# Column tiles for the value products and row tiles for the scores in a gated cross-attention and mixture-of-experts layer

## The chip, the cores and the metric

The kernel runs on one core of a Trainium2 chip. The metric is the device time of one execution in microseconds. The engines are named as the profile names them: PE is the matrix engine TensorE (PEld its weight loads), DVE is VectorE, ACT is ScalarE, POOL is GpSimd, and SP is the engine that issues most of the transfers.

## The reference

One decoder layer on x of 2 x 1024 tokens of 256 values: gated cross-attention to a context of 154 tokens with 16 heads of 16 values, then a gated feed-forward part with one shared expert and two of eight routed ones. All of it is fp32. Every projection but the router's has a bias.

```python
def reference(x, ctx_1024, mask_BxSxS2_ik1, g_xattn, g_ffn, ...):
    # _L0_xattn_ref(q = layernorm(x), k = v = ctx_1024, ...)
        qp = (q @ Wq.T + bq).reshape(b, t_q, h, d // h).transpose(0, 2, 1, 3)
        kp = (k @ Wk.T + bk).reshape(b, t_kv, h, d // h).transpose(0, 2, 1, 3)
        vp = (v @ Wv.T + bv).reshape(b, t_kv, h, d // h).transpose(0, 2, 1, 3)
        scores = jnp.einsum('bhqd,bhkd->bhqk', qp, kp) / jnp.sqrt(jnp.float32(d))
        scores = jnp.where((attention_mask == 1)[:, None, :, :], -jnp.inf, scores)
        attn = jax.nn.softmax(scores, axis=-1)
        out = jnp.einsum('bhqk,bhkd->bhqd', attn, vp)
    # _moe_forward(layernorm(x), ...): gelu in its tanh form
            shared = new_gelu(xf @ Wfc_s + bfc_s) @ Wproj_s + bproj_s
            probs = jax.nn.softmax(xf @ Wr, axis=-1)
            topk_p, topk_i = jax.lax.top_k(probs, 2)      # then divided by their sum
            routed = sum over e: (new_gelu(xf @ Wfc[e] + bfc[e]) @ Wproj[e] + bproj[e]) * gate[:, e:e + 1]
    x = x + jnp.tanh(g_xattn[0]) * _L0_xattn_ref(...)
    x = x + jnp.tanh(g_ffn[0]) * _L0_ffn_ref(_layernorm(x, axis=-1), ...)
```

## The kernel before, in words

The 2048 tokens are 16 tiles of 128, taken two at a time: eight attention groups. A setup (to about 21 us) loads weights and context and makes keys, values and the first queries. The groups follow, to about 229 us; then the expert stage (shared expert for all tokens, routed experts on sorted blocks), to about 603; then the routed results are added and stored.

Each engine has a program of its own, written by hand; semaphores tie the programs together. There is no scheduler: an engine runs its instructions in the order of its program, and one that waits holds all that stand behind it. A `body(g)` on PE, ACT and DVE lists a group's work.

**A group** has four steps, in the order half 0 tile 0, half 0 tile 1, half 1 tile 0, half 1 tile 1, where a half is eight heads. Before the change each step is three units, `HEADS` of 3, 3 and 2 heads, twelve units in all. Unit u does, in this order:

- `scores(u)` on PE: four matmuls into one bank of PSUM, 128 queries by 462 (or 308) columns, all 128 rows deep. Keys stand in a block form `kb` (a head's 16 rows filled, other heads' rows zero), so that one matmul over all rows gives three heads side by side. Queries and keys are split into two rounded parts, "hi" and "lo" (type fp32r): hi by hi, hi by lo, lo by hi, and a fourth matmul adds the mask.
- `maxima(u)` on DVE reduces the bank to the largest (negated: smallest) value of each head, and `exps(u)` on ACT takes the exponentials, one instruction a head, into `prob`, and frees the bank (`s_free`).
- `turn(u - 3)` on PE transposes the probabilities of three units ago into a bank `turned`, four chunks of 128 columns (two for a step's last unit); `turned_hi` (ACT) rounds it to `pt_hi`, and `turned_lo` (DVE, one unit later) subtracts to `pt_lo` and frees the bank (`t_free`).
- `pv` on PE multiplies the transposed probabilities by the values. Values stand in a block form of ten chunks, `vs` hi and lo, and each chunk takes three matmuls (hi hi, lo hi, hi lo) with 256 columns and 128 output rows: 30 matmuls for each half. The list is cut into pieces (`PV_FIRST`, `PV_SECOND`), which stand in units 0, 2, 6, 7, 8 and behind the group's last.

Between these, at fixed units, stand the rest of the neighbour groups' work: the next group's norm and queries (`y1`, `q_product` in the last unit, whose hi and lo parts ACT and DVE make), the last group's output (`out_turned`, then `group_out` on DVE with the multiplication by `rden`), and the second norm with the router's logits for the group before that (`y2`, `router_logits` in unit 3). On DVE `denominators` makes `rden`.

PSUM's eight banks are three for scores, three for `turned`, one for value products and one, `misc`, for the rest. The value blocks are made through DRAM in the setup and in group 0: SP zeroes two DRAM tensors (hi and lo), writes the values' hi and lo parts as blocks, and loads them (`load_v`) again when the second batch begins.

Of the kernel before, what the change touches and what calls it, by code (L numbers as in the profile page):

```python
# [21 lines left out]
FP32 = mybir.dt.float32  # L22
FP32R = mybir.dt.float32r
# [5 lines left out]
P = 128  # L29
# [12 lines left out]
HEADS = [(0, 3), (3, 3), (6, 2)]  # L42
# [4 lines left out]
NB = len(HEADS)  # L47
# [6 lines left out]
PV_FIRST = {0: (4, 7), 2: (7, 10)}  # L54
PV_SECOND = {6: (0, 4), 7: (4, 7), 8: (7, 10)}
Q_UNIT = UNITS - 1
FC_UNITS = (2, 3, 4, 5)
S_BANKS, T_BANKS = 3, 3
# [24 lines left out]
def build(nc, x, ctx_kv, mask, g_xattn, g_ffn, wq, bq, wk, bk, wv, bv,  # L83
          wfc_s, bfc_s, wproj_s, bproj_s, wr, wfc, bfc, wproj, bproj, out):
    ctx = ExitStack()
    with ctx:
# [5 lines left out]

        def sem(name):
            return ctx.enter_context(nc.semaphore(name))
# [5 lines left out]
        vx = [nc.dram_tensor(f"v_blocks_{n}", [B, HALVES, NCH * P, P], FP32, kind="Internal").ap() for n in ("hi", "lo")]  # L100
# [55 lines left out]
        vs = [att_sb(f"vs_{n}", [P, HALVES, NCH, P], FP32R) for n in ("hi", "lo")]  # L156
# [15 lines left out]
        v_hi = tmp("v_hi", [P, B, D], FP32R)  # L172
        v_lo = tmp("v_lo", [P, B, D], FP32R)
        vr_hi = tmp("vr_hi", [KVR, B, D], FP32R)
        vr_lo = tmp("vr_lo", [KVR, B, D], FP32R)
# [20 lines left out]
        pt_hi = att_sb("pt_hi", [P, HALVES, NCH, GN], FP32R)  # L196
        pt_lo = att_sb("pt_lo", [P, HALVES, NCH, GN], FP32R)
# [51 lines left out]
        s_bank = [ps(f"scores_{i}") for i in range(S_BANKS)]  # L249
# [15 lines left out]
        VX_WRITES = 16 * 4 * HALVES  # L265
# [10 lines left out]
        v_hi_ready = sem("v_hi_ready")  # L276
        v_ready = sem("v_ready")
# [14 lines left out]
        t_hi = sem("t_hi")  # L292
        t_free = sem("t_free")
# [49 lines left out]
        x_bank, y_bank, h_bank = t_bank[0], (pv_bank, t_bank[1]), (*s_bank, t_bank[2])  # L343
# [36 lines left out]
        def _(sp):  # L380
            with nc.allow_non_contiguous_dma(reason="small columns"):
# [15 lines left out]
                def zero_v(b):  # L397
                    for t in vx:
                        for h in range(HALVES):
                            sp.dma_start(t[b, h].rearrange("(p c a) f -> p c (a f)", p=P, a=D // P),  # L400
                                         zeros[:, :].unsqueeze(1).to_broadcast([P, NCH * P // D, D])).then_inc(vx_zero[b], 16)

                def blocks_of_v(b):

                    sp.wait_ge(vx_zero[b], 16 * 2 * HALVES)
                    for t, va, vb in zip(vx, (v_hi, v_lo), (vr_hi, vr_lo)):
                        for hf in range(HALVES):
                            for src, r0, n in ((va, 0, P), (vb, P, KVR)):
# [225 lines left out]
        def _(pe):  # L634
# [90 lines left out]
            def pv(hf, c0, c1):  # L725
# [6 lines left out]
                if c1 == NCH:  # L732
                    last.then_inc(pv_done, 1)
# [852 lines left out]
```

## Time and profile before

| | us |
|---|---|
| three runs: median (least to most) | 622.97 (622.23 to 624.82) |
| the profiled execution: its time, its span | 620.35, 618.6 |
| PE busy | 582.5 (94 %) |
| PEld busy | 563.5 (91 %) |
| DVE busy | 521.4 (84 %) |
| ACT busy | 396.5 (64 %) |
| POOL busy | 157.7 (25 %) |

The mean granted clock of PE is 0.986 of full. The span is what the profile covers, from first to last instruction; an execution's own time is 1.75 us more here. Busy shares are means over stages that differ, so they are read by stage: the first score matmuls of the eight groups start at 20.9, 49.0, 73.4, 98.8, 124.2, 149.8, 175.1 and 200.7 us.

### The profile page before, as it was taken

What the parts mean: (1) busy time and instruction counts of PE and PEld (TensorE: products, weight loads), DVE (VectorE), ACT (ScalarE), POOL (GpSimd) and SP (SyncE); (2) the same over time, 40 slices, a digit from 0 to 9 for tenths busy, and PEclk for the clock granted to TensorE, in tenths of its full rate; (3) what the DMA queues carried; (4) which work ended last, traced back from release to release, by engine and by line L of the source; (5) the groups of instructions that cost most, each with busy time, mean ns of one, the idle gap of its engine ahead of it and who ended that gap; (6) DMA issues with size and microseconds to landing.
All of it is one profiled execution on the core that took longest, in us unless ns stands there. A gap on an engine that the chain in (4) does not pass through costs nothing.

```text
span 618.6 us, 14341 instructions
## 1 busy us (share of the span) xinstructions
PE 582.5 (94%) x4621; PEld 563.5 (91%) x4621; DVE 521.4 (84%) x1160; ACT 396.5 (64%) x1177; POOL 157.7 (25%) x186
## 2 busy tenths in 40 slices
PE   5788999999999988899999999999999999999994
PEld 4578898998988988899999999999999999999993
DVE  3787888788889779894999899899899899899688
ACT  2577787877878874222776776676677677677240
POOL 2211000000000001200344445445455455352100
PEclk9969999999999999899999999999999999999998
DMA  8896000037000111026365666775775775771362
GB/s 230 251 251 167 31 19 19 1 102 226 12 17 1 35 34 36 19 69 221 108 235 201 228 239 195 230 251 173 240 242 182 241 247 178 220 240 35 119 213 94
DMA packets 81116, 90.53 MB, mean 146 GB/s; under 512 B 15353, under 2 KB 72057, under 8 KB 80953
## 3 DMA queue, kind: packets, MB, share of 16 engines
q1 hardware_dynamic: 76665, 79.86, 40.2%
q0 software_dynamic: 4416, 10.24, 5.6%
q8 instruction: 18, 0.29, 0.2%
q14 instruction: 17, 0.14, 0.1%
HBM read 75.81 MB, written 16.10 MB: 149 GB/s over the span
## 4 chain that ended last, share of the span: by engine, by line
PE 56%; issue 31%; DVE 8%; POOL 1%; SPq 1%; DMA 1%; ACT 1%; POOLq 0%; ACTq 0%; DVEq 0%
PE scores L844 19%; PE products_pv L858 14%; PE turned L858 14%; PE turned L844 6%; PE turned L830 2%; DVE X L1544 1%; DMA mask_i<-in_mask_BxSxS_ik_dram 1%; DVE ht_lo L1344 1%; DVE pj_lo L1323 1%; POOL kb L575 1%; PE misc L906 1%; DVE negmax L1151 0%; ACT kb L943 0%; DVE ht_hi L1338 0%; DVE X L1355 0%
## 5 line engine op out<-in xcount | busy, mean ns | idle before, releaser
L954 ACT ACTIVATE prob<-scores,negmax 128x154 f32<-128x154 f32 x256 | 97.5, 394 | 42.4 <-DVE negmax L1151 36.0
L1054 ACT ACTIVATE h_f<-scores,b_now 128x256 f32<-128x256 f32 x186 | 78.2, 472 | 59.5 <-PE scores L844 39.8
L982 ACT ACTIVATE pj_hi<-raw_pj 128x512 fp32r<-128x512 f32 x100 | 60.2, 628 | 68.9 <-PE turned L858 68.9
L844 PE MATMUL scores<-rows_turned_hi,fc_hi 128*128 128x256 f32 x372 | 104.0, 279 | 0.0
L844 PE MATMUL scores<-rows_turned_hi,fc_lo 128*128 128x256 f32 x372 | 103.6, 279 | 0.0
L844 PE MATMUL scores<-rows_turned_lo,fc_hi 128*128 128x256 f32 x372 | 103.6, 278 | 0.0
L1344 DVE TENSOR_TENSOR ht_lo<-h_f,ht_hi 128x512 fp32r<-128x512 f32 x124 | 85.7, 691 | 3.4
L858 PE MATMUL products_pv<-pj_hi,ht_hi 128*128 128x256 f32 x248 | 73.5, 296 | 2.9 <-DVE ht_lo L1344 2.5
L600 POOL DMA_INDIRECT rows<-x_rows,src_row x46 | 48.3, 1051 | 88.1 <-issue 47.4
L858 PE MATMUL products_pv<-pj_lo,ht_hi 128*128 128x256 f32 x248 | 70.6, 284 | 0.0
L858 PE MATMUL products_pv<-pj_hi,ht_lo 128*128 128x256 f32 x248 | 70.5, 284 | 0.0
L844 PEld LDWEIGHTS scores<-rows_turned_hi,fc_hi 128*128 128x128 f32 x372 | 70.5, 190 | 0.0
L858 PE MATMUL turned<-pj_hi,ht_hi 128*128 128x256 f32 x248 | 70.0, 282 | 0.0
L858 PE MATMUL turned<-pj_lo,ht_hi 128*128 128x256 f32 x248 | 70.0, 282 | 0.0
L858 PE MATMUL turned<-pj_hi,ht_lo 128*128 128x256 f32 x248 | 69.9, 282 | 0.0
L844 PEld LDWEIGHTS scores<-rows_turned_lo,fc_hi 128*128 128x128 f32 x372 | 69.9, 188 | 0.0
L844 PEld LDWEIGHTS scores<-rows_turned_hi,fc_lo 128*128 128x128 f32 x372 | 69.8, 188 | 0.0
L1151 DVE TENSOR_REDUCE negmax<-scores 128x3 f32<-128x462 f32 (+1 forms) x96 | 55.5, 579 | 16.9 <-PE scores L708 16.2
L1338 DVE CAST ht_hi<-h_f 128x512 fp32r<-128x512 f32 x124 | 55.3, 446 | 14.8 <-ACT h_f L1054 14.0
L1198 DVE TENSOR_TENSOR fc_lo<-raw_fc,fc_hi 128x512 fp32r<-128x512 f32 x100 | 66.2, 682 | 0.9
L1323 DVE TENSOR_TENSOR pj_lo<-raw_pj,pj_hi 128x512 fp32r<-128x512 f32 x100 | 66.6, 688 | 0.1
L567 POOL TENSOR_TENSOR rstd<-veps,neg_half 128x2 f32<-128x2 f32 x16 | 11.2, 703 | 210.4 <-DVE veps L1118 210.4
(197 smaller groups left out, 1726.1 us busy)
## 6 DMA issues: line engine op xcount, KB each, us to landing
raw_pj<-in_L_ffn_Wproj_dram SPq DMA_DIRECT2D x46, 512.0 KB, 5.0
raw_fc<-in_L_ffn_Wfc_dram SPq DMA_DIRECT2D x23, 1024.0 KB, 5.0
v_blocks_hi<-zeros SPq DMA_DIRECT2D x4, 640.0 KB, 7.3
v_blocks_lo<-zeros SPq DMA_DIRECT2D x4, 640.0 KB, 7.8
vs_hi<-v_blocks_hi SPq DMA_DIRECT2D x4, 640.0 KB, 4.8
vs_lo<-v_blocks_lo SPq DMA_DIRECT2D x4, 640.0 KB, 6.6
z_of_choice<-z_rows SPq DMA_DIRECT2D x4, 640.0 KB, 7.1
X<-in_x_dram SPq DMA_DIRECT2D x8, 256.0 KB, 5.4
```

The costliest lines, as they stand in the source:

```text
L600: nc.gpsimd.indirect_dma_start(out=xr[:, i, :], out_offset=None, in_=x_rows, in_offset=bass.IndirectOffsetOnAxis(ap=src_row[:, BT * t + i: ...
L830: last = nc.tensor.transpose(x_bank[:, (k * BT + i) * P:(k * BT + i + 1) * P], xr[:, i, k * P:(k + 1) * P], ident[:, :])
L844: last = mm(h_bank[p][:, c * BN:(c + 1) * BN], w[:, k, hid], xx[:, k, :], start=k == 0 and i == 0, stop=k == KC - 1 and i == 2)
L858: last = mm(y_bank[i][:, 0:D], h[:, c, i * P:(i + 1) * P], w[slot][:, c, :], start=c == 0 and j == 0, stop=c == HC - 1 and j == 2)
L954: last = A(prob[:, n, h * KV:(h + 1) * KV], s_bank[u % S_BANKS][:, (h - h0) * KV:(h - h0 + 1) * KV], ACT.Exp, bias=negmax[:, par, j, hf, h ...
L982: A(pj_hi[slot][:, 2 * p:2 * p + 2, :], raw_pj[slot][:, 2 * p:2 * p + 2, :], ACT.Copy).then_inc(pj_his, 1)
L1054: last = A(h_f[:, p, c, :], h_bank[p][:, c * BN:(c + 1) * BN], ACT.Gelu_apprx_tanh, bias=b1_now[:, par, 2 * p + c:2 * p + c + 1])
L1151: V.tensor_reduce(negmax[:, par, j, hf, h0:h0 + nh], s_bank[u % S_BANKS][:, 0:nh * KV].rearrange("p (h k) -> p h k", k=KV), axis=AX.X, op= ...
L1198: V.tensor_tensor(fc_lo[:, :, cols], raw_fc[slot][:, :, cols], fc_hi[:, :, cols].bitcast(FP32), ALU.subtract)\
L1323: V.tensor_tensor(pj_lo[slot][:, chunks, :], raw_pj[slot][:, chunks, :], pj_hi[slot][:, chunks, :].bitcast(FP32), ALU.subtract)\
L1338: V.tensor_copy(ht_hi[:, pair, :], h_f[:, p]).then_inc(dv, 1)
L1344: V.tensor_tensor(ht_lo[:, pair, :], h_f[:, p], ht_hi[:, pair, :].bitcast(FP32), ALU.subtract).then_inc(h_ready, 1)
```

## The change

**Scores.** A step is two sub-steps of four heads. A sub-step has two banks, held in one tensor `s_two[i]`, so four banks serve scores. The array is used in tiles of 32 rows, which are two heads: tile t takes the query rows and key rows 32t to 32t + 31 and gives 308 columns, two heads. Sub-step i has tiles 2i and 2i + 1, each with a bank of its own; their three products are listed by turns, and two matmuls over all 128 rows add the mask. Maxima and exponentials work on four heads at a time, and `s_free`, `s_full`, `s_max` count sub-steps. The unit order stays; the third unit of a step has no scores.

**Turns.** Two banks instead of three, each with its own `t_free`. The transposed probabilities stay fp32 and are copied once to `pt`: turns of the even bank by ACT, of the odd bank by DVE.

**Value products.** Plain fp32, one operand each, in tiles of 32 columns: tile t holds two heads (32 output rows). Thirteen products for a half in four rounds (`PV_ROUNDS`, lists of tile and chunk; each chunk goes only to the tiles whose heads it holds). They stand in one piece, half 1 of the group before in unit 5, half 0 in unit 11.

**The rest.** `vs` is one fp32 tensor: half the DRAM traffic, and the hi/lo split of values on ACT and DVE in group 0 is gone. PE's loop over groups 2 to 5 is written out. The expert stage's banks are named anew.

```diff
+PV_ROUNDS = [[(0, 0), (1, 2), (2, 4), (3, 7)], [(0, 1), (1, 3), (2, 5), (3, 8)], [(0, 2), (1, 4), (2, 6), (3, 9)], [(2, 7)]]
+PV_FIRST, PV_SECOND = 11, 5
-S_BANKS, T_BANKS = 3, 3
+T_BANKS = 2
...
-        s_bank = [ps(f"scores_{i}") for i in range(S_BANKS)]
+        s_two = [ps_two(f"scores_{i}") for i in range(SUBS)]
+        s_bank = [s_two[i // 2][:, i % 2, :] for i in range(2 * SUBS)]
...
             def scores(g, b, par, u):
-                pe.wait_ge(s_free, g * UNITS + u + 1)
-                mm(out, qh, kh, start=True, stop=False)
-                mm(out, qh, kl, start=False, stop=False)
-                mm(out, ql, kh, start=False, stop=False)
-                mm(out, ident_r[:, :], mask_big[:, bass.ds(g * GT + j, 1), :].to_broadcast([P, nh, KV]), start=False, stop=True)\
-                    .then_inc(s_full, 1)
+                pe.wait_ge(s_free, (g * STEPS + n) * SUBS + i + 1)
+                for a, (q, k) in enumerate(((qh, kh), (qh, kl), (ql, kh))):
+                    for r in range(2):
+                        t = 2 * i + r
+                        rows_t = slice(t * 2 * HD, (t + 1) * 2 * HD)
+                        mm(s_two[i][:, r, 0:PAIR], q[rows_t], k[rows_t, t * PAIR:(t + 1) * PAIR], start=a == 0, stop=False)
+                for r in range(2):
+                    last = mm(s_two[i][:, r, 0:PAIR], ident_r[:, :], mask_big[...].to_broadcast([P, 2, KV]), start=False, stop=True)
+                last.then_inc(s_full, 1)
...
             def turn(g, v):
-                pe.wait_ge(t_free, g * UNITS + v + 1)
+                pe.wait_ge(t_free[bank], g * T_TURNS + v // T_BANKS + 1)
...
-            def pv(hf, c0, c1):
-                for c in range(c0, c1):
-                    for i, (v, p) in enumerate(((vs[0], pt_hi), (vs[1], pt_hi), (vs[0], pt_lo))):
-                        last = mm(pv_bank[:, hf * GN:(hf + 1) * GN], v[0:r, hf, c, :], p[0:r, hf, c, :],
+            def pv(hf):
+                for r in PV_ROUNDS:
+                    for t, c in r:
+                        last = mm(pv_bank[t * 32:(t + 1) * 32, hf * GN:(hf + 1) * GN], vs[0:k, hf, c, t * 32:(t + 1) * 32], pt[0:k, hf, c, :],
...
-            def turned_hi(g, v):
+            def turned(g, v):
+                if bank == 1:
+                    return
-                    last = A(pt_hi[0:r, hf, a:z, j * P:(j + 1) * P],
+                    last = A(pt[0:r, hf, a:z, j * P:(j + 1) * P],
...
-            def turned_lo(g, v):
+            def turned(g, v):
+                if bank == 0:
+                    return
-                    last = V.tensor_tensor(pt_lo[0:r, hf, a:z, cols],
+                    last = V.tensor_copy(pt[0:r, hf, a:z, j * P:(j + 1) * P],
-                last.then_inc(t_free, 1)
+                last.then_inc(t_free[bank], 1)
```

The order of PE's program, group 1, around the end of step 1, before. `turned` is a transpose, `scores` with 308 or 462 columns one unit's scores; the value products follow in pieces.

```order
L721 MATMUL turned<-ident,prob 128x128 [waits t_free,s_free]
L721 MATMUL turned<-ident,prob 80x128
L705 MATMUL scores<-kb,q_hi 128x462 [waits s_free,m_free]
L706 MATMUL scores<-kb,q_hi 128x462
L707 MATMUL scores<-kb,q_lo 128x462
L708 MATMUL scores<-mask_big,ident_r 128x462
L730 MATMUL products_pv<-pt_hi,vs_hi 128x256 [waits t_free,ld_v_1]
L730 MATMUL products_pv<-pt_hi,vs_lo 128x256
L730 MATMUL products_pv<-pt_lo,vs_hi 128x256
```

The same place of PE's program after the change.

```order
L721 MATMUL turned<-ident,prob 128x128 [waits t_free_1,s_free]
L721 MATMUL turned<-ident,prob 128x128 x3
L737 MATMUL products_pv<-pt,vs 32x256 [waits t_free_1,t_free_0,ld_v_1]
L737 MATMUL products_pv<-pt,vs 32x256 x12
L721 MATMUL turned<-ident,prob 128x128 [waits t_free_0,s_free]
L721 MATMUL turned<-ident,prob 80x128
L705 MATMUL scores<-kb,q_hi 128x308 [waits s_free,m_free]
L705 MATMUL scores<-kb,q_hi 128x308 x3
L705 MATMUL scores<-kb,q_lo 128x308 x2
L707 MATMUL scores<-mask_big,ident_r 128x308 x2
```

The value products of a half stand in one run behind a turn of four chunks, ahead of step 0's last turn, of two, and not behind the next step's first scores; each turn waits for one of two banks by name.

The order of DVE's program, group 1, around the denominators that stand in its step 2, before. `negmax` is a reduce of one score unit, `pt_lo` the subtraction that frees a turned bank.

```order
L1151 TENSOR_REDUCE negmax<-scores 128x3 [waits s_full]
L1170 TENSOR_SCALAR some<-negmax 128x2
L1172 TENSOR_TENSOR rden<-psums,some 128x32 [waits dv]
L1173 RECIPROCAL rden<-rden 128x32 [waits dv]
L1174 TENSOR_TENSOR rden<-rden,some 128x32 [waits dv]
L1160 TENSOR_TENSOR pt_lo<-turned,pt_hi 128x4x128 [waits t_hi,dv]
L1151 TENSOR_REDUCE negmax<-scores 128x2 [waits s_full]
```

The same place after the change.

```order
L1159 COPY pt<-turned 128x4x128 [waits t_full,pv_done]
L1145 TENSOR_REDUCE negmax<-scores 128x4 [waits s_full] x2
L1168 TENSOR_SCALAR some<-negmax 128x2
L1170 TENSOR_TENSOR rden<-psums,some 128x32 [waits dv]
L1171 RECIPROCAL rden<-rden 128x32 [waits dv]
L1172 TENSOR_TENSOR rden<-rden,some 128x32 [waits dv]
L1159 COPY pt<-turned 128x4x128 [waits t_full,dv]
```

Both reduces of a step stand ahead of the denominators, and the copy that frees the odd turned bank stands behind all of them, with no subtraction in between.

## Rows read from the trace of the kernel before

**Rows 1.** Busy time by stretch: groups 0 and 2; us, then busy (x instructions).

```profile
core 0: us, PE busy (x) PEld busy (x) DVE busy (x) ACT busy (x) POOL busy (x), PEclk, DMA share, GB/s
20.90:48.99 28.09, 20.20 (x106) 17.10 (x106) 21.52 (x46) 17.77 (x75) 3.67 (x3) 0.82 0.87 242
...
73.43:98.85 25.42, 24.58 (x183) 23.14 (x181) 21.09 (x58) 20.31 (x85) 1.39 (x2) 1.00 0.03 11
```

**Rows 2.** Timeline, all engines, group 3: start, us, engine, line, operation, count.

```profile
113.28 0.37 PE L708 MATMUL scores<-mask_big,ident_r 128*128 x1
...
113.69 0.64 DVE L1151 TENSOR_REDUCE negmax<-scores 128x3 f32<-128x462 f32 x1 [1.17 <-PE scores L708]
...
114.24 0.16 DVE L1170 TENSOR_SCALAR some<-negmax 128x2 f32<-128x2 f32 x1
...
114.36 0.39 ACT L954 ACTIVATE prob<-scores,negmax 128x154 f32<-128x154 f32 x1 [0.43 <-DVE negmax L1151]
...
114.55 0.60 PE L721 MATMUL turned<-ident,prob 128*128 128x128 f32 x4
...
114.91 0.39 PE L705 MATMUL scores<-kb,q_hi 128*128 x1
...
115.13 0.30 PE L706 MATMUL scores<-kb,q_hi 128*128 x1
...
115.27 0.30 PE L707 MATMUL scores<-kb,q_lo 128*128 x1
...
115.27 0.69 DVE L1160 TENSOR_TENSOR pt_lo<-turned,pt_hi 128x512 fp32r<-128x512 f32 x1
```

**Rows 3.** Timeline of PE, group 4: a turn of two, scores, router matmuls.

```profile
130.65 0.38 PE L721 MATMUL turned<-ident,prob 128*128 128x128 f32 x2
130.79 0.45 PE L705 MATMUL scores<-kb,q_hi 128*128 x1
...
131.85 0.26 PE L756 MATMUL misc<-wr_parts,y2t_hi 128*128 128x16 f32 x1
131.96 0.26 PE L756 MATMUL misc<-wr_parts,y2t_lo 128*128 128x16 f32 x1
```

**Rows 4.** Timeline of PE, setup: fp32 products of 256 columns, six instructions.

```profile
18.83 1.46 PE L688 MATMUL turned<-wv_t,ctx_t 128*26 128x256 f32 x6
```

**Rows 5.** Timeline of PEld, setup: two weight loads of 26 columns.

```profile
18.59 0.13 PEld L688 LDWEIGHTS turned<-wv_t,ctx_t 128*26 128x26 f32 x2 [0.33 <-issue]
```

**Rows 6.** DVE's groups by form, 73.43 to 200.73: busy, mean ns | idle before.

```profile
L1151 DVE TENSOR_REDUCE negmax<-scores 128x2 f32<-128x308 f32 x21 | 9.9, 471 | 1.1 <-PE scores L708 1.1
```

**Rows 7.** Timeline, all engines, end of group 3: exponentials, output, q product.

```profile
118.62 0.39 ACT L954 ACTIVATE prob<-scores,negmax 128x154 f32<-128x154 f32 x1 [0.53 <-DVE negmax L1151]
...
119.73 0.60 ACT L966 ACTIVATE pt_hi<-turned 128x512 fp32r<-128x512 f32 x1
119.73 0.68 DVE L1179 TENSOR_TENSOR att<-misc,rden 128x512 f32<-128x512 f32 x1
...
120.47 0.39 PE L665 MATMUL misc<-rows_turned_hi,wq_hi 128*128 128x256 f32 x1 [0.46 <-DVE att L1179]
```

**Rows 8.** Timeline of ACT and DVE, group 4: turned y2.

```profile
130.08 0.63 ACT L932 ACTIVATE y2t_hi<-misc 128x512 fp32r<-128x512 f32 x1
...
130.74 0.69 DVE L1130 TENSOR_TENSOR y2t_lo<-misc,y2t_hi 128x512 fp32r<-128x512 f32 x1 [0.48 <-ACT y2t_hi L932]
```

**Rows 9.** Timeline of ACT and DVE, end of group 3 and start of 4.

```profile
122.19 0.84 ACT L937 ACTIVATE q_hi<-misc,bq_neg 128x256 fp32r<-128x256 f32 x2 [0.26 <-PE misc L665]
123.06 0.88 DVE L1135 SCALAR_TENSOR_TENSOR q_lo<-misc,bq_neg,q_hi 128x256 fp32r<-128x256 f32 x2 [1.02 <-ACT q_hi L937]
123.86 0.47 DVE L1151 TENSOR_REDUCE negmax<-scores 128x2 f32<-128x308 f32 x1
124.24 0.68 DVE L1160 TENSOR_TENSOR pt_lo<-turned,pt_hi 128x512 fp32r<-128x512 f32 x1
...
124.85 0.42 DVE L1112 BATCH_NORM_STATS2 stats<-X 128x6 f32 x1
...
125.92 0.17 DVE L1118 TENSOR_SCALAR veps<-mv 128x2 f32<-128x2 f32 x1
```

**Rows 10.** Timeline of DVE, group 0: the values' split.

```profile
26.36 0.69 DVE L1287 TENSOR_TENSOR v_lo<-v_f,v_hi 128x512 fp32r<-128x512 f32 x1 [1.81 <-ACT v_hi L989]
```

More of the change, by code:

```diff
@@ L51 @@
 LATE_LO = 4
-PV_FIRST = {0: (4, 7), 2: (7, 10)}
-PV_SECOND = {6: (0, 4), 7: (4, 7), 8: (7, 10)}
+PV_ROUNDS = [[(0, 0), (1, 2), (2, 4), (3, 7)], [(0, 1), (1, 3), (2, 5), (3, 8)], [(0, 2), (1, 4), (2, 6), (3, 9)], [(2, 7)]]
+PV_PARTS = [sum(p == t for r in PV_ROUNDS for p, _ in r) for t in range(4)]
+PV_FIRST, PV_SECOND = 11, 5
 Q_UNIT = UNITS - 1
 FC_UNITS = (2, 3, 4, 5)
-S_BANKS, T_BANKS = 3, 3
+T_BANKS = 2
+T_TURNS = UNITS // T_BANKS
 KVR = KV - P
@@ L291, in build @@
         t_full = sem("t_full")
-        t_hi = sem("t_hi")
-        t_free = sem("t_free")
+        t_free = [sem(f"t_free_{i}") for i in range(T_BANKS)]
         pv_done = sem("pv_done")
@@ L528, in _ @@
             nc.gpsimd.memset(neg_half[:, :], -0.5).then_inc(c_pool, 1)
-            pool.sem_inc(s_free, S_BANKS)
+            pool.sem_inc(s_free, SUBS)
             pool.sem_inc(t_full, UNITS - NB + 1)
-            pool.sem_inc(t_free, T_BANKS)
+            for i in range(T_BANKS):
+                pool.sem_inc(t_free[i], 1)
             pool.sem_inc(pv_done, 2)
@@ L645, in _ @@
             for k in range(KC):
-                bank = (t_bank[2], t_bank[0])[k]
+                bank = (s_bank[3], t_bank[0])[k]
                 for b in range(B):
@@ L810, in _ @@
                 pe.wait_ge(kb_ready[1][hf], 2)
-            with pe.Fori(1, GROUPS // 2 - 1) as i:
-                body(i * 2, (i * 2) // BG, (i * 2 - 1) // BG, 0, 2, True)
-                body(i * 2 + 1, (i * 2 + 1) // BG, (i * 2) // BG, 1, 2, True)
+            for g in range(2, GROUPS - 2):
+                body(g, g // BG, (g - 1) // BG, g % 2, 2, True)
             body(GROUPS - 2, B - 1, B - 1, 0, 2, True)
@@ L947, in exps @@
                 n, i, hf, j = unit(u)
[L948 removed]
+                if i >= SUBS:
+                    return
                 if i == 0:
                     act.wait_ge(t_full, g * UNITS + u + 1)
[L952 to L955 removed]
+                act.wait_ge(s_max, g * STEPS * SUBS + n * SUBS + i + 1)
+                for h in range(SH):
+                    head = SH * i + h
+                    last = A(prob[:, n, head * KV:(head + 1) * KV], s_two[i][:, h // 2, (h % 2) * KV:(h % 2 + 1) * KV], ACT.Exp,
+                             bias=negmax[:, par, j, hf, head:head + 1], scale=-1.0, accum_out=psums[:, par, j, hf, head:head + 1])
                 last.then_inc(s_free, 1)
[L958 removed]
+            def turned(g, v):
                 n, i, hf, j = unit(v)
+                bank = v % T_BANKS
+                if bank == 1:
+                    return
                 c0, m = CHUNKS[i]
[L961 removed]
+                if j == 0:
                     act.wait_ge(pv_done, g * 2 + hf + 1)
@@ L1014, in body @@
                         base += 1
-                    if not before:
-                        work_ahead(u)
                     if u >= LATE_T or before:
-                        turned_hi(g, u - LATE_T)
+                        turned(g, u - LATE_T)
             for i, w in ((1, wk_t), (2, wv_t)):
@@ L1076, in _ @@
             for u in range(LATE_T):
-                turned_hi(GROUPS, u - LATE_T)
+                turned(GROUPS, u - LATE_T)
             hi_of(y2t_hi[:, :, :], M_ALL - 5)
@@ L1491, in _ @@
             for u in range(LATE_LO):
[L1492 removed]
+                turned(GROUPS, u - LATE_LO)
             lo_of(y2t_lo[:, :, :], y2t_hi[:, :, :], 2 * GROUPS - 1)
```

139 lines of the change are left out of this document (59 added, 80 removed).

## The prediction

> **What bounds the kernel now.** I read the busy shares by stretch first, one stretch for each attention group [rows 1]. A steady group lasts 25.42 us and TensorE is busy for 24.58 of them; group 0, which runs beside the setup, lasts 28.09 with TensorE busy 20.20 and a mean granted clock of 0.82. So eight groups fill the time from 20.9 to 229 us, and in the steady ones TensorE's queue is the bound, VectorE (21.09) and ScalarE (20.31) following. Behind 229 us stands the expert stage, which the edit leaves as it is. I then read single instructions [rows 2 to 6] for prices, and last the hand-overs between engines [rows 2, 7 to 9], because TensorE's own work shrinks here and the question is what it then waits for.
>
> **Scores.** A step is one half of the heads for one 128-token tile, four steps to a group. The step had twelve score matmuls, all 128 rows deep; it now has sixteen of 308 columns: per sub-step (four heads) six on 32 rows, two tiles by turns, and two full ones for the mask. A 308-column matmul is followed after 0.14, the first one behind transposes after 0.22, 0.08 more [rows 2]. The bounds of a sub-step S: if two tiles stream side by side and their weight loads do too, 5 x 0.14 + 0.08 = 0.78. Each matmul here brings its own weight load of 128 columns, and even the 16-column router matmuls come no closer than 0.11 [rows 3]. Six such loads one behind another make 6 x 0.11 + 2 x 0.14 + 0.08 = 1.02. At the dear end TensorE empties on each change between 32 and 128 rows: a short matmul's record outlasts its 0.14 by 0.16 (0.30 long, 0.14 apart [rows 2]), so 1.02 + 2 x 0.16 = 1.34. I take 1.02, nearest to the router rows. The Trainium skill, "TensorEngine Tiling (Array Packing)", section Key Properties, says a change of tiling mode drains TensorE; that speaks for 1.34, and no row of this kernel has a tile to show it.
>
> **Value products.** Per half 30 matmuls of rounded parts become 13 in plain fp32. A 256-column fp32 product is two instructions 0.216 apart (six in 1.46, the last of them 0.38 long: 1.08 / 5) [rows 4], so 0.43 for one. Four rounds side by side cost 4 x 0.43 = 1.73; all 26 instructions one after another 5.62. Two weight loads of 26 columns take 0.13 together [rows 5], so loads don't bind. I take 1.73: neighbours in the list go to different columns of the array, and all that the rows show to hold a matmul back is the stream before it. Between the ends lies the first rival.
>
> **Copies and maxima.** The hi/lo split of turned probabilities goes: one copy per turn, every other one on ScalarE, the rest on VectorE. The reduce grows from 462 to 616 elements: from 0.47 and 0.64 for 308 and 462 [rows 6, 2] I add 0.17, so it holds VectorE for 0.55 + 0.17 = 0.72 and releases ScalarE after 0.67 + 0.17 = 0.84. An exponential costs 0.37 (three between 118.62 and 119.73) and a copy 0.60 [rows 7]; four exponentials take 1.48. Each engine sheds six of its twelve passes a group over turned tiles, some 3.6, so both fall to about 17 us a group and are not the bound.
>
> **What is new as a wait.** Transposes rotate over two banks instead of three, so a turn waits for the copy of the turn two before it, and the value products stand in two lumps instead of pieces that filled gaps. I therefore sum a steady group along its longest chain, by steps:
> - Step 0, up to the router product: S, 0.20 to the reduce (113.69 - 113.28, less 0.21 of stream) [rows 2], 0.84, two sets of exponentials 2.96 (the chain is on ScalarE), 0.66 until VectorE has ScalarE's copy of turned y2 [rows 8], 0.74 for its subtraction as seen by TensorE (like 119.73 to 120.47 [rows 7]): S + 5.40. TensorE stands idle meanwhile; before, it had scores and products there.
> - Rest of step 1: router 8 x 0.11, turn of four 0.36 [rows 2], S, turn 0.36, value products V, turn of two 0.14 [rows 3]: S + V + 1.74.
> - Step 2: S, four transposes 0.44, turn 0.36, S, 0.20, reduce 0.72, the denominators 1.03 that stand ahead of the copy on VectorE (114.24 to 115.27) [rows 2], copy 0.74, turn 0.14: 2S + 3.63. This is the turn that waits for a bank.
> - Step 3: S, 0.36, S, 0.20, 0.72, the multiplication by the denominators 0.74, q product 1.50 (120.47 to some 0.2 before 122.19) [rows 7, 9], 0.14, V: 2S + V + 3.66.
> Together 6S + 2V + 14.43. One thing more: VectorE ends a group with q_lo, a copy and the statistics, 0.20 + 0.87 + 0.80 + 0.61 + 1.17 (1.07 to the last one's start, 0.10 of it) = 3.65 after the q product [rows 9]; the next reduce could start 0.14 + V + 0.20 + S after it, so a short V leaves 3.31 - V - S of lateness. With S = 1.02 and V = 1.73: 6.12 + 3.46 + 14.43 + 0.56 = 24.57, or 0.85 less than 25.42. TensorE's own work would be 18.8 (8S, 3.44 of turns, 2V, the q product 1.50, twelve other transposes 1.32, the router 0.88): nearly 6 us of what is taken from it turn into waiting.
>
> **Times over the whole.** Seven groups at -0.85 give -6.0; groups 1 and 7 lack some of the chain and I let them stand for steady ones. In group 0 the value split falls away, for which VectorE waited 1.81 and worked 1.2 while a finished score bank stood behind it [rows 10]: -3.0. The v blocks' transfers halve; TensorE waits for none of them after 20.9 us, so nothing. The unrolled TensorE program replaces register work that sat beside matmuls: nothing. Sum -9.0. The profiled execution took 620.35 us (span 618.6); the runs' median is 622.97, 2.6 above. Taken off the median: 614. With S = 0.78 the group is 23.37 and the time 606; with 1.34 it is 26.17 and 625.
>
> **Rivals.**
> 1. Strict order. The two instructions of one fp32 product use the same columns and stand next to each other, so if TensorE starts matmuls only in program order, the second waits out the first and holds the next tile: only two streams overlap, V = 14 x 0.216 = 3.02. Then 26.59 a group, +8.2 - 3.0: 628, slower; from S = 0.78 to 1.34, 618 to 642. At S = 0.83 it breaks even with the old group. For it: the program order of the pairs [rows 4]; against: those rows have all tiles on the same columns, so they cannot show overlap at all. The Trainium skill, "TensorE: Matmul & The Clock Gate", Part 3 (row/col tiling), states that matmuls start and end strictly in program order, which is this rival's mechanism; no run shown here has tiles.
> 2. The tiles don't run side by side at all (the edit does not do what it says): V = 5.62, S = 8 x 0.14 + 0.08 = 1.20, group 32.9, 672; with S = 0.78 still 655.
> 3. The clock. In group 0 TensorE had gaps and the mean granted clock was 0.82 [rows 1], so part of it ran at 1.2 GHz and not at 2.4. If gaps keep it at 1.2 through another group or two, 18.8 us of work double and 5.8 of that fit in idle time: +13 for each, 627 to 640.
> 4. The chain has more slack than I give it and TensorE stays back to back: 18.8 a group, 573.
>
> **How the numbers follow.** Forecast 0.44, strict order 0.33, no overlap 0.11, clock 0.07, TensorE alone 0.05. Half a per cent, 3.1 us, is about what a measurement of this kernel tells from no change. The forecast lies below 619.9 but for its dearest scores (0.37 of 0.44, 0.04 within the half per cent); strict order lies there with cheap scores (0.05 of 0.33, and 0.09 within); TensorE alone does. Faster 0.47, same 0.13, slower 0.40. The range leaves out TensorE alone and most of the no-overlap case: 603 to 656; the forecast's own is 606 to 625.
>
> **What would show it.** In the new profile: a group period near 24.6 between the first score matmuls of successive groups; 13 fp32 pairs done in 1.7 to 1.8 (3.0 means strict order, 5.6 none); a sub-step in about 1.0; TensorE idle in front of the router matmuls, of the q product and of the turn of two in steps 0 and 2, with VectorE named as releaser; about 17 us of busy time a group on VectorE and ScalarE; an expert stage of unchanged length. Wrong would be a clock below 1.00 after group 1, a first value product waiting for a load, or turns that wait for ScalarE rather than VectorE.

## The result, and the profile after

The changed kernel takes 660.81 us in the median of four runs (651.36 to 669.05), the kernel before 623.75: a ratio of 1.0468 (95 % interval 1.0409 to 1.0526). The ratio counts only the two quicker runs (651.36 and 654.24, mean 652.8); in the two others the granted clock was lower still (0.893 and 0.895 against 0.921 and 0.919). The forecast was 614, the range ended at 656, and faster was held likelier than slower: the kernel got slower, by more than any priced rival but the one without any overlap.

The page of the changed kernel first: busy time of the engines, then TensorE's and the clock's line over 40 equal slices of 16.2 us.

```profile
PE 594.7 (92%) x4685; PEld 530.3 (82%) x4685; DVE 494.4 (76%) x1062; ACT 374.9 (58%) x1111; POOL 156.9 (24%) x186
...
PE   6988898788989897789999999999999999999994
...
PEclk9759777988967777999999999999999999999997
```

TensorE is busy for 12 us more than before (582.5), although the edit takes work from it, while VectorE and ScalarE are busy for less. The clock's line tells why: through the attention stage (the first 16 slices) it stands at 5 to 9 tenths. Work at half the clock counts as busy for twice as long (four transposes take 0.43 us from 123.54 on, at a clock of 1.00, and 0.85 from 131.72 on, at 0.50), so busy time hides the loss.

Busy time by attention group, cut as in [rows 1] at the first score matmul of each group (groups 0 to 3, 6 and 7, the last with its tail), then the expert stage: us, busy of PE, PEld, DVE, ACT and POOL with instructions, granted clock, DMA share, GB/s.

```profile
21.18:51.25 30.07, 25.51 (x136) 18.55 (x136) 19.22 (x37) 16.14 (x74) 3.65 (x3) 0.60 0.53 146
51.25:78.79 27.54, 23.39 (x177) 16.80 (x176) 16.76 (x35) 17.13 (x76) 2.90 (x2) 0.88 0.01 2
78.79:110.51 31.72, 27.88 (x189) 19.70 (x188) 17.73 (x46) 17.77 (x77) 1.38 (x2) 0.78 0.03 9
110.51:137.48 26.97, 23.27 (x189) 16.87 (x188) 17.61 (x46) 17.64 (x77) 1.38 (x2) 0.94 0.04 12
...
194.39:225.94 31.55, 27.90 (x189) 19.46 (x188) 20.05 (x50) 19.69 (x81) 1.38 (x2) 0.78 0.03 10
225.94:262.69 36.75, 31.09 (x225) 21.89 (x225) 20.37 (x53) 20.23 (x82) 1.38 (x2) 0.81 0.10 29
262.69:640.60 377.91, 371.82 (x3150) 370.61 (x3149) 331.05 (x674) 223.57 (x474) 136.14 (x149) 0.99 0.55 179
```

The same cut of the kernel before has its expert stage here:

```profile
234.00:609.62 375.62, 371.09 (x3150) 369.69 (x3149) 329.93 (x672) 223.21 (x472) 136.87 (x149) 1.00 0.55 180
```

The groups last from 21.18 to 262.69 instead of 20.91 to 234.00, so 28.4 of the profiled execution's 31 us more (span 649.6 against 618.6) lie in the attention stage. In [rows 1] a steady group had a clock of 1.00 and took 25.42; here no group has 1.00, and the period goes with the clock: 26.97 at 0.94, 31.72 at 0.78. Two questions follow: why even the quickest group is longer than before, and why the clock falls.

The timeline of PE and DVE in group 3 shows the new instructions and one wait (start, us, engine, line, operation, count, idle before and its releaser).

```profile
110.51 0.55 PE L705 MATMUL scores<-kb,q_hi 32*128 32x308 f32 x4
...
110.89 0.31 PE L705 MATMUL scores<-kb,q_lo 32*128 32x308 f32 x2
...
111.14 0.56 PE L707 MATMUL scores<-mask_big,ident_r 128*128 128x308 f32 x2
...
111.53 0.60 PE L721 MATMUL turned<-ident,prob 128*128 128x128 f32 x4
...
120.29 1.93 PE L737 MATMUL products_pv<-pt,vs 128*32 128x256 f32 x26
...
122.15 0.44 PE L721 MATMUL turned<-ident,prob 128*128 128x128 f32 x2
...
127.56 0.69 DVE L1159 COPY pt<-turned 128x512 f32<-128x512 f32 x1
...
128.40 0.41 PE L721 MATMUL turned<-ident,prob 128*128 128x128 f32 x2 [2.28 <-DVE pt L1159]
```

A sub-step takes 111.53 - 110.51 = 1.02 us, and 26 value instructions take 122.15 - 120.29 = 1.86. The tiles do run side by side, also those of the scores: the two matmuls from 110.89 on last 0.31 together. But TensorE stands still for 2.28 us in front of the turn in step 2, and what comes behind is this, by stretches of 2 us (columns as above; the clock is the third number from the end):

```profile
124.00:126.00 2.00, 2.00 (x18) 1.53 (x16) 0.81 (x2) 1.43 (x8) 0.00 (x0) 1.00 0.00 0
126.00:128.00 2.00, 0.12 (x2) 0.00 (x0) 1.77 (x6) 1.60 (x10) 0.00 (x0) 1.00 0.00 0
128.00:130.00 2.00, 1.60 (x13) 1.26 (x14) 0.99 (x3) 1.61 (x5) 0.00 (x0) 1.00 0.00 0
130.00:132.00 2.00, 2.00 (x14) 1.48 (x13) 1.17 (x4) 1.22 (x7) 0.00 (x0) 0.67 0.00 0
132.00:134.00 2.00, 2.00 (x10) 1.67 (x9) 1.79 (x3) 2.00 (x11) 0.00 (x0) 0.50 0.04 8
134.00:136.00 2.00, 2.00 (x22) 1.72 (x25) 0.42 (x1) 0.87 (x5) 0.00 (x0) 0.98 0.00 0
```

TensorE runs at 2.4 GHz up to the wait and for some 2 us behind it, and then at 1.2 GHz (0.50) for 3 to 4 us while it has work all the time. In group 2, where the same wait ends at 99.93, half clock begins with the first work behind it and lasts to 106.8:

```profile
98.00:100.00 2.00, 0.07 (x1) 0.10 (x2) 1.56 (x6) 1.91 (x9) 0.00 (x0) 0.99 0.00 0
100.00:102.00 2.00, 2.00 (x10) 1.32 (x10) 0.69 (x1) 1.14 (x3) 0.00 (x0) 0.50 0.00 0
```

So the delay of 2 us in group 3 is no rule: groups 2 to 6 all have this wait, and half clock begins 2.3 us behind its end in groups 3 and 4, within 0.7 us of it in 2 and 6, and still inside the wait in 5.

### The profile page after: what moved, and what is told of

It is laid out like the page before. It is cut to its first block, busy times and chain, and to the rows that moved or that the text cites. A ratio compares the mean times of both kernels' runs of the same rounds, so it can differ in the third digit from the quotient of the medians.

```text
span 649.6 us, 14161 instructions
## 1 busy us (share of the span) xinstructions
PE 594.7 (92%) x4685; PEld 530.3 (82%) x4685; DVE 494.4 (76%) x1062; ACT 374.9 (58%) x1111; POOL 156.9 (24%) x186
## 4 chain that ended last, share of the span: by engine, by line
PE 56%; issue 34%; DVE 7%; POOL 1%; DMA 1%; ACT 0%; SPq 0%; POOLq 0%; ACTq 0%; DVEq 0%
PE scores L843 24%; PE products_pv L857 13%; PE turned L857 13%; PE turned L829 2%; DVE X L1539 1%; DVE ht_lo L1339 1%; DVE pj_lo L1318 1%; POOL kb L573 1%; DMA w<-in_L_xattn_Wv_dram 1%; PE turned L686 1%; PE misc L903 1%; PE scores L705 0%; PE scores L640 0%; DVE ht_hi L1333 0%; DVE X L1350 0%
## 5 line engine op out<-in xcount | busy, mean ns | idle before, releaser
L1047 ACT ACTIVATE h_f<-scores,b_now 128x256 f32<-128x256 f32 x248 | 104.1, 471 | 76.7 <-PE scores L843 57.1
L843 PE MATMUL scores<-rows_turned_hi,fc_hi 128*128 128x256 f32 x496 | 138.4, 279 | 0.0
L843 PE MATMUL scores<-rows_turned_lo,fc_hi 128*128 128x256 f32 x496 | 138.1, 279 | 0.0
L843 PE MATMUL scores<-rows_turned_hi,fc_lo 128*128 128x256 f32 x496 | 138.1, 278 | 0.0
L1145 DVE TENSOR_REDUCE negmax<-scores 128x4 f32<-128x616 f32 x64 | 51.0, 796 | 56.6 <-PE scores L707 56.1
L843 PEld LDWEIGHTS scores<-rows_turned_hi,fc_hi 128*128 128x128 f32 x496 | 94.0, 190 | 0.0
L843 PEld LDWEIGHTS scores<-rows_turned_lo,fc_hi 128*128 128x128 f32 x496 | 93.2, 188 | 0.0
L843 PEld LDWEIGHTS scores<-rows_turned_hi,fc_lo 128*128 128x128 f32 x496 | 93.1, 188 | 0.0
L721 PE MATMUL turned<-ident,prob 128*128 128x128 f32 x320 | 63.4, 325 | 21.8 <-DVE pt L1159 21.0
L721 PEld LDWEIGHTS turned<-ident,prob 128*128 128x128 f32 x320 | 45.4, 165 | 30.4 <-ACT prob L953 20.2
```

Source lines behind the costliest of these rows:

```text
L721: last = nc.tensor.transpose(t_bank[bank][0:r, (c - c0) * P:(c - c0 + 1) * P], prob[:, n, c * P:c * P + r], ident[:, :])
L843: last = mm(h_bank[p][:, c * BN:(c + 1) * BN], w[:, k, hid], xx[:, k, :], start=k == 0 and i == 0, stop=k == KC - 1 and i == 2)
L1047: last = A(h_f[:, p, c, :], h_bank[p][:, c * BN:(c + 1) * BN], ACT.Gelu_apprx_tanh, bias=b1_now[:, par, 2 * p + c:2 * p + c + 1])
L1145: V.tensor_reduce(negmax[:, par, j, hf, SH * i:SH * (i + 1)].rearrange("p (a h) -> p a h", a=2), s_two[i][:, :, 0:PAIR].rearrange("p a (h ...
```

## Experiments

Theories: **clock** (gaps, or the 32-row tiles, make the granted clock fall, and that is most of the loss) and **chain** (the hand-overs between engines became longer, and the clock only stretches what would have waited). Later the chain theory is split into the two turned banks and the sub-steps of four heads. Every kernel is timed beside the kernel before (medians 623.3 to 624.2).

### More work in the gap

The value products of half 1 made twice, the second time in the gap.

```diff
                     if u == PV_SECOND and before:
                         pv_inputs(b_before, 1, g * T_TURNS)
-                        pv(1)
+                        pv(1, False)
+                    if u == 8 and before:
+                        pv(1)
```

> The changed kernel, with the 13 value products of half 1 made twice: in unit 5 as before, and once more in unit 8, where TensorE waited 2.3 us for VectorE's copy; only the second set is counted by the semaphore. It adds 1.86 us of work a group and takes nothing away. Clock theory (most of the loss is the granted clock falling to half a few us behind that gap): the gap closes, groups 2 to 6 come to at most 27.3 us with a mean granted clock above 0.93 (0.78 to 0.94 without), and the run takes 635 to 645 instead of 651 to 669, with more work. Chain theory (the hand-overs and the tiles set the period, the clock only stretches work that would have waited anyway): 651 or more.

644.69 us (ratio 1.0321, 1.0265 to 1.0376), so 8 us less than the changed kernel's 652.8 and 16 less than its median, with 13 us more work for TensorE. Groups 2, 3, 5 and 6 take 27.6 to 27.9 us at 0.94, group 4 29.6 at 0.88, all above the 27.3 of the forecast. The clock theory holds in direction, but the clock isn't back to 1.00: in groups 2 and 3 it now falls behind step 0, where TensorE has a string of waits of some 0.3 to 0.65 us.

### The same work moved into the gap

```diff
-PV_FIRST, PV_SECOND = 11, 5
+PV_FIRST, PV_SECOND = 11, 8
```

> The changed kernel, with the value products of half 1 moved from unit 5 to unit 8, into the gap of 2.3 us ahead of the turn of two chunks in step 2. Both theories take 1.86 us a group off step 1 (seven groups: 13). Clock theory: the clock also stays up behind the filled gap, groups 2 to 6 at 24.5 to 25.5 us, 622 to 632 in all. Chain theory alone: 638 to 645 with the clock no higher than without.

648.79 us (1.0392, 1.0338 to 1.0446): neither. 1.86 us a group less in the chain, and the groups take 27.2 to 30.2 us at 0.77 to 0.87. With the lump gone from step 1, half clock sets in behind step 0's waits and lasts from 7 to 14 us. The run alone can't separate the two theories; it shows that the long gap isn't the only one that matters.

### Each half of the change alone

The value products' half: single fp32 copies, column tiles, lumps in units 5 and 11, with the old score units and three turned banks. The scores' half: sub-steps, 32-row tiles, two turned banks, with the old value products.

```diff
# value products' half, against the changed kernel (scores, maxima and exponentials as before)
-T_BANKS = 2
+S_BANKS, T_BANKS = 3, 3
...
# scores' half, against the kernel before (scores, maxima and exponentials as changed)
-S_BANKS, T_BANKS = 3, 3
+T_BANKS = 2
```

> The value products' half of the change alone: plain fp32 in four column tiles, one copy of turned tiles (even turns by ScalarE, odd by VectorE), in lumps in units 5 and 11; scores in units of 3, 3 and 2 heads over all 128 rows, three score banks and three turned banks as in the kernel before. If the loss comes from the scores' half (sub-steps, two turned banks): TensorE's work falls by 3.5 us a group, the period to 22 to 24, the time to 603 to 615. If the lumps and gaps of the value products cost the clock by themselves: 623 or more, with a granted clock below 0.97 in the groups.

> The scores' half of the change alone: sub-steps of four heads in 32-row tiles, four score banks, two turned banks; value products as in the kernel before (three rounded products of each chunk, in pieces), turned tiles in hi and lo parts. If the loss comes from this half: over 635, and TensorE waits for the turned banks. If this half is harmless: within 1 % of 623, since the scores save some 2 us of TensorE's work a group.

The value products' half: **608.12 us** (0.9747, 0.97 to 0.9793). The scores' half: **666.08 us** (1.0686, 1.0643 to 1.0729). The change is one good half and one bad one. (The bad half's waits for a turned bank, which it was to show, are short: 1.3 us at the longest.) One steady group of each, columns as above, the value products' half first:

```profile
92.96:117.14 24.18, 22.21 (x173) 17.41 (x172) 17.76 (x50) 17.73 (x79) 1.38 (x2) 1.00 0.04 13
```

```profile
85.09:116.82 31.73, 29.52 (x198) 24.41 (x198) 21.21 (x55) 20.03 (x85) 1.38 (x2) 0.84 0.03 9
116.82:144.66 27.84, 25.32 (x198) 21.01 (x197) 20.75 (x54) 20.05 (x85) 1.38 (x2) 1.00 0.03 11
```

The first has 2 us of idle TensorE in every group and keeps its clock. The second, at a clock of 1.00, is 2.5 us longer than a group before (25.36 beside it), so the chain theory has a share of its own; at 0.84 it is 6.4 longer.

### Rows without tiles

The one edit in both: the score products go over all 128 rows. Everything else, waits and order, stays; TensorE does more.

```diff
-                        mm(s_two[i][:, r, 0:PAIR], q[rows_t], k[rows_t, t * PAIR:(t + 1) * PAIR], start=a == 0, stop=False)
+                        mm(s_two[i][:, r, 0:PAIR], q, k[:, t * PAIR:(t + 1) * PAIR], start=a == 0, stop=False)
```

> The changed kernel with its score products over all 128 rows (each tile's keys stand in block form, so the same columns come out), everything else as changed: sub-steps, four score banks, two turned banks, column tiles for the value products. TensorE's work per sub-step is 8 x 0.14 + 0.08 = 1.2 us instead of the measured 1.02. If the 32-row tiles are what brings the clock down: groups at 26.5 to 28 us with a granted clock of 0.97 or more, 627 to 640 us, faster than the changed kernel although TensorE does more. If the structure (sub-steps, two turned banks) and its gaps do it: clock 0.78 to 0.94 as in the changed kernel, 650 to 670.

> The scores' half alone (value products in rounded parts as before), with the score products over all 128 rows. With 32-row tiles this half took 666 us; its one group at full clock took 27.8 us. Tile theory: clock 0.99 or more in groups 1 to 6, groups at 27 to 28.5, 640 to 648. Structure theory: 660 or more and the clock falls as with the tiles.

637.16 us (1.0216, 1.0195 to 1.0237) against 652.8 to 660.8 with tiles, and 648.03 (1.0378, 1.0357 to 1.0398) against 666.08. Of the changed kernel without row tiles, group 0 and two steady groups:

```profile
22.30:49.56 27.26, 19.99 (x137) 17.04 (x138) 19.04 (x37) 15.95 (x74) 3.53 (x3) 0.87 0.57 157
...
132.36:159.01 26.65, 22.29 (x189) 18.84 (x189) 17.48 (x46) 17.55 (x77) 1.39 (x2) 1.00 0.43 138
159.01:186.86 27.85, 23.84 (x189) 20.33 (x188) 17.53 (x46) 17.62 (x77) 1.38 (x2) 0.94 0.03 11
```

and of its timeline the same wait in group 4:

```profile
150.70 0.41 PE L721 MATMUL turned<-ident,prob 128*128 128x128 f32 x2 [2.28 <-DVE pt L1159]
```

The wait is the same to the hundredth, 2.28 us. Groups 2 to 6 of both kernels have it, of 2.2 to 2.3 us: half clock at or behind it lasts 7, 3, 3, 10 and 7 us with row tiles, and 3, 3, 0, 3 and 0 without. Group 0 stands at 0.87 instead of 0.60 and is 2.8 us shorter. In the scores' half without row tiles the clock is 1.00 in all groups from 1 on; its group 3:

```profile
109.99:138.06 28.07, 25.62 (x198) 24.13 (x197) 20.79 (x54) 20.05 (x85) 1.38 (x2) 1.00 0.03 11
```

So the 32-row tiles take the clock down; gaps of the same length cost less, or nothing, without them.

The edit also gives TensorE more work, 8 x 0.23 us a group, which could hold the clock up by itself. Two pairs of kernels speak against it. The scores' half with row tiles has TensorE busy for 25.32 of 27.84 us even in its group at full clock, and stands at 0.84 to 0.94 in the other groups from 1 on; the changed kernel without row tiles has it busy for 22.29 of 26.65 and stands at 0.94 or 1.00 in groups 1 to 6. And the kernel with half 1 moved to unit 8, with row tiles, has waits of 0.8 us at the longest in groups 2 to 6, 11.2 us in all, and stands at 0.77 to 0.87 there (group 4 below); the value products' half, without, has waits of 0.8 us at the longest in these groups, 10.1 in all, and stands at 1.00:

```profile
137.22:167.38 30.16, 27.77 (x189) 19.98 (x188) 17.46 (x46) 17.60 (x77) 1.38 (x2) 0.77 0.33 108
```

What it is in the row tiles, the rows left idle or the changes between tiled and full matmuls, no run separates.

### Shorter waits

Three moves on the changed kernel: half 1 in unit 8, the denominators behind VectorE's copy, the router products one unit later. Then the same with row tiles only from group 2 on, and with no row tiles; and the move of the denominators alone.

```diff
-PV_FIRST, PV_SECOND = 11, 5
+PV_FIRST, PV_SECOND = 11, 8
...
-                    if u == 3 and before == 2:
+                    if u == 4 and before == 2:
                         router_logits(base + 1)
...
-                    if u == 7 and before:
-                        denominators(1 - par)
...
                         turned(g, u - LATE_LO)
+                    if u == 7 and before:
+                        denominators(1 - par)
...
# row tiles from group 2 on
-                        rows_t = slice(t * 2 * HD, (t + 1) * 2 * HD)
+                        rows_t = slice(t * 2 * HD, (t + 1) * 2 * HD) if g >= 2 else slice(0, P)
```

> The changed kernel with its three longest TensorE waits shortened: value products of half 1 in unit 8 (in front of the turn that waited 2.3 us), the denominators behind VectorE's copy of the turned tile instead of ahead of it, the router products in unit 4 instead of 3. Tile theory: the clock falls all the same behind some smaller gap (0.80 to 0.95), 630 to 645. Gap theory (only long gaps matter): clock 0.97 or more, groups at 23.5 to 24.5, 605 to 618.

> The kernel with value products of half 1 in unit 8, denominators behind the copy and router products in unit 4, and with 32-row tiles only from group 2 on; groups 0 and 1, where TensorE has longer waits, have their scores over all 128 rows. With tiles everywhere these two groups took 30.1 and 27.7 us at a granted clock of 0.60 and 0.75. If the tiles lower the clock there: 27 and 24.5 us at 0.87 or more, and 611 to 618 for the run. If the waits alone do: no change, 620 or more.

> The same three moves (unit 8, denominators, router in unit 4) with scores over all 128 rows in all groups. Scores cost TensorE 8 x 0.2 = 1.6 us more a group than with tiles. If the tiles gain anything at full clock: groups 0.5 to 1.5 us longer than the 23.65 with tiles, clock 1.00 from group 1 on, 612 to 620. If the period is set by the other engines: within 0.3 us of 23.65, 609 to 613.

> The changed kernel with one move on VectorE: the denominators stand behind the copy of the turned tile in step 2, not ahead of it. The wait of 2.3 us in front of TensorE's turn of two chunks should become 1.2 to 1.3. If the length of that one gap is what brings the clock down: groups 3 to 6 without the drop behind step 2, 1.1 us off each besides, 630 to 640. If any gap among row tiles does: the clock stays at 0.78 to 0.94 in the groups, 645 to 660.

All three moves with tiles: 623.0 us in the median, 617.64 to 632.22 over eight runs (0.9948, 0.9917 to 0.9978). With tiles from group 2 on: 622.84, 617.27 to 635.24 over ten runs (0.9943, 0.9906 to 0.9979). Without row tiles: 615.72, 614.42 to 616.4 (0.9869, 0.9845 to 0.9892). The denominators alone: 660.64 us, the time of the changed kernel; the waits for VectorE's copy are 1.1 us at the longest, and groups 2 to 6 all stand at 0.78.

Against the forecasts: the time of all three moves lies in neither range. With tiles from group 2 on, the time says that the waits alone do it, groups 0 and 1 (below) that the tiles do. Without row tiles the time is in the first range and the length of the groups in the second. With the denominators alone the clock is that of the second range, the time just above it.

Of the kernel with tiles everywhere, group 1, two steady groups and group 6:

```profile
53.92:81.61 27.69, 25.93 (x177) 18.51 (x176) 15.89 (x35) 17.00 (x76) 2.90 (x2) 0.75 0.01 1
...
105.39:129.02 23.63, 21.74 (x189) 15.62 (x188) 17.34 (x46) 17.46 (x77) 1.38 (x2) 1.00 0.04 13
...
153.02:176.66 23.64, 21.72 (x190) 15.62 (x190) 17.34 (x46) 17.47 (x77) 1.38 (x2) 1.00 0.09 30
176.66:204.17 27.51, 25.06 (x190) 17.34 (x189) 19.32 (x49) 19.56 (x81) 1.39 (x2) 0.88 0.03 11
```

and without row tiles the second of these:

```profile
98.65:122.43 23.78, 22.18 (x189) 18.81 (x189) 17.34 (x46) 17.50 (x77) 1.39 (x2) 1.00 0.04 13
```

Once the waits are short, the clock stays up through the steady groups even with tiles, and the period falls to 23.6. But at full clock the tiles are worth only 0.15 us of it (23.63 against 23.78): TensorE's shorter work turns into waiting. In groups 0 and 1, with longer waits (up to 1.9 and 1.1 us), the clock still falls: 0.60 and 0.75 with tiles, 0.94 and 1.00 without. In group 6 it falls too, 0.88 against 1.00, although no wait there is longer than the 0.6 us of the steady groups. With full rows in groups 0 and 1 only, these two took 27.96 and 24.66 instead of 30.10 and 27.69, as the tile theory said; yet group 6 fell to 0.77 in that profile and took 2 us back, and the median over all runs didn't move. Neither the denominators alone nor the value products alone brought the clock back, the three moves together did in the steady groups: so the gaps act together. Which of them the clock tolerates wasn't settled.

### Banks, column tiles, and the better half tuned

```diff
# two turned banks in the value products' half
-S_BANKS, T_BANKS = 3, 3
+S_BANKS, T_BANKS = 3, 2
...
# the value products' half without column tiles
-                for r in PV_ROUNDS:
-                    for t, c in r:
+                for c in range(NCH):
+                    last = mm(pv_bank[:, hf * GN:(hf + 1) * GN], vs[0:k, hf, c, :], pt[0:k, hf, c, :], start=c == 0, stop=c == NCH - 1)
```

> The value products' half alone (608 us, groups 24.2 us), with two turned banks instead of three (the third bank stands unused in the groups); scores in three units over all 128 rows as before. Bank theory (with two banks a turn waits for the copy of the turn two before, 2.3 us in step 2 of the changed kernel): groups at 25.5 to 26.6 us with a wait of 1 us or more in front of a turn, 618 to 628. Sub-step theory (reduces and exponentials of four heads at a time lengthen the chain): groups at 24.2 to 24.8, 608 to 613.

> The value products' half alone (608 us) without column tiles: ten plain fp32 products of 128 output rows for each half, 20 instructions at 0.216 us, 4.3 us a half instead of the measured 1.86. If the column tiles bring the gain: groups longer by 2 x 2.45 less what fits in TensorE's 2 us of waits, 27 to 29 us, 630 to 645. If the gain comes from the single copy of the turned tiles and the tiles are hidden anyway: 24.2 to 25, 608 to 615.

Two banks: 618.12 us (0.9909, 0.9892 to 0.9925), so 10.0 us for the bank. Groups take 24.85 to 25.05, less than forecast, and the waits of TensorE in group 3 name the bank (sum, times and longest; with three banks it is 0.5):

```profile
PE turned L718 <- DVE pt L1153: 1.6, 1, 1.6
```

Without column tiles: 638.18 us (1.0229, 1.0211 to 1.0246), 30 us more than with them and 15 more than the kernel before, groups at 28.25 to 28.48. The gain of this half is the column tiles.

The value products' half with the denominators behind the copy and the router in unit 4 (the router's and the denominators' edits of the diff under "Shorter waits"), and the same with the turn of y2 and its parts one unit later:

> The value products' half alone (608 us) with the denominators behind the copy and the router products in unit 4, the turn of y2 in unit 1 as before. Waits taken out on TensorE: 0.49 and 0.30 us a group. Forecast: groups at 23.4 to 23.7 instead of 24.2, clock 1.00, 602 to 606. If, as with three moves, the time comes back as other waits: 24.0 or more, 607 to 611.

> The value products' half alone (608 us), with three waits taken out: denominators behind the copy (0.49 us a group), the turn of y2 and its hi and lo parts one unit later (0.64), the router products in unit 4 (0.30). Both theories: groups at 22.7 to 23.3 instead of 24.2, clock 1.00, 596 to 602.

**603.13 us** (0.9658, 0.963 to 0.9686) for the two moves: groups of 23.57 to 23.74, clock 1.00, faster than both kernels. Its group 3:

```profile
93.57:117.17 23.60, 21.87 (x174) 17.50 (x173) 17.67 (x50) 17.68 (x79) 1.39 (x2) 1.00 0.04 13
```

With the third move 611.21 (0.9786, 0.9766 to 0.9807): the forecast of 596 to 602 was wrong, since the moved turn made TensorE wait 0.9 us for y2's lower part where it had waited 0.3, the groups stayed at 24.1, and two of them fell to a clock of 0.93.

## Why the prediction was wrong, point by point

The account, one edit at each step, by medians (at the end the 652.8 of the ratio): value products' half 623.75 to 608.1 (-15.6), the third turned bank taken away 618.1 (+10.0), sub-steps of four heads 637.2 (+19.0), row tiles 652.8 (+15.6, or +23.6 by the median of all runs). The step of +19.0 has clock in it as well: its groups 1 to 6 take 26.25 to 26.65 us at 1.00 and 27.08 to 27.99 at 0.94.

- **Scores, S = 1.02**: measured 1.02, but by luck. I got it from six weight loads one behind another, 0.11 apart. In the trace the matmuls of two tiles start within 0.01 us of each other (110.51), the four loads there are done in 0.30, so tiles and loads do run side by side, as in the case of 0.78. The difference to 0.78 goes mostly at the change to full matmuls: the two for the mask take 0.39 (111.14 to 111.53) where two full ones behind full ones take 0.30 (133.31 to 133.61 in the kernel without row tiles), and the last pair of tiled ones takes 0.25 (110.89 to 111.14) where the pair before takes 0.13 (from 110.76).
- **Value products, V = 1.73**: measured 1.86. **Strict order** (V = 3.02) and **no overlap** (5.62) are ruled out: in the trace four products of different columns start within 0.02 us of each other, and the next four 0.22 later. The Trainium skill, "TensorE: Matmul & The Clock Gate", Part 3 (row/col tiling), holds that matmuls start and end in program order. The trace doesn't show the program's order, only that the price I drew from it for this list of products doesn't occur. My premise that the two instructions of a product start one behind the other fails: the one product of 80 rows has its two at 121.20 and 121.42, and three of other tiles start in between.
- **The drain at a change of tiles**: a turn of four chunks in front of row-tiled scores takes 0.58 us (118.17 to 118.75) where I took 0.36; in front of full-row scores it takes 0.41 (140.37 to 140.78 in the kernel without row tiles). So a change does cost some 0.17, where I put nothing outside S.
- **The sum of the chain**: with the measured S and V it gives 6.12 + 3.72 + 14.43 + 0.43 of lateness = 24.70 for a group. Group 3 took 26.97: 6.75 up to the router (6.85 by the sum), 5.26 to step 2 (4.62), 6.22 to step 3 (5.67), 8.74 to the next group (7.56). Step 3 has the half clock in it. In the kernel without row tiles, at a clock of 1.00 and with S = 1.25, the sum gives 25.85 and the group took 26.65: 7.10, 5.13, 6.27 and 8.15 by the same steps, each 0.13 to 0.28 above its sum. The chain was read rightly and came out 3 % short there; the turn that I named as waiting for a bank is the one that waits, 2.28 us.
- **The step that failed** is that I summed the forecast at full clock. I had counted nearly 6 us of waits a group into a kernel whose steady groups had none to speak of, and took the one stretch where the trace already showed waits and a clock of 0.82 [rows 1] for a matter of a group or two (rival 3: 0.07, 627 to 640). My own sign of being wrong, a clock below 1.00 after group 1, came true. The clock fell in all eight groups, to 0.60 to 0.94, and behind each of the five waits of 2.2 to 2.3 us. By its column TensorE ran at half clock for some 89 us of the attention stage, against 10 before; as that doubles the time of its work, up to half of the difference, 39 us, can be its price (an estimate, and an upper one: not all of that work is on the chain). Taking the row tiles away gave back 15.6. The clock should have been a rival with a real chance, and that row tiles matter to it stands in no row of the kernel before, which has none. The Trainium skill, "TensorE: Matmul & The Clock Gate", section "A second HAM failure mode: psum-queue depth-cycling", tells of a kernel in which short idle spells between groups of matmuls, while PSUM banks are cycled, make the clock swing between its levels. The groups at 0.78 to 0.94 agree with it; the value products' half, with waits of up to 0.8 us and banks cycled too, keeps 1.00 from group 1 on, so such spells alone don't decide.
- **A second error** is that I weighed the change as one thing. Its halves are worth -15.6 and, on top of that, +45 (with the tiles' clock); no rival priced the value products without the new scores.
- **Group 0, -3.0**: with the old scores it is 4.3 shorter (23.77 against 28.08), and the new sub-steps and their clock of 0.60 turn that into +2.0.
- **Other engines**: VectorE and ScalarE at 17.6 us a group, as forecast (about 17). **Expert stage**: 377.9 against 375.6; between 376.9 and 379.2 in all the kernels tried, a small change that I did not look into.

## What to carry to other kernels

When an edit takes work from a TensorE that was back to back, price what the waits do to the granted clock as well as the waits; look whether the kernel already has a stretch with gaps, and what clock it got there. Row tiles make a score step shorter in the records and can still lose, since the engine they leave idle isn't the bound and the clock falls sooner with them. Busy time of TensorE says nothing without the clock beside it, and a change with two halves is worth timing by halves.

## What the runs showed of the hardware

- Same order, same longest wait: with 32-row score tiles the granted clock of the attention groups was 0.60 to 0.94, with 128-row ones 0.87 to 1.00; in the scores' half 0.84 to 1.00 against 1.00 from group 1 on. Column tiles of 32 by themselves (608.1 us) had 1.00 in groups with 2 us of waits; in the kernel of 611.2 us two of their groups fell to 0.93.
- In five groups with the same wait of 2.2 to 2.3 us, half clock began between 0.7 us before the wait's end and 2.3 us behind it, and lasted 3 to 10 us, through unbroken work once the wait was over. The same wait without row tiles brought 3 us of half clock in three groups and none in two.
- Adding 1.86 us of TensorE work a group in a gap made the kernel faster than without it (644.7 against 652.8 to 660.8).
- Four fp32 products of 256 columns in four column tiles take 0.43 us together, as long as one by itself ([rows 4]: 0.216 for each of its two instructions).
- Two matmuls of 308 columns on 32-row tiles start within 0.01 us of each other and take 0.31 together; a change between tiled and full matmuls costs 0.1 to 0.2 us (0.58 against 0.41 for a turn of four).
